# Four graph layers on eight cores: recurrent stage by graph, TensorE's input parts, squarings and layer-norm boundaries in another order

### What is the reference?

```python
# layer 2 (L1): two graph convolutions, then an LSTM over windows of p = 1, 2, 3, 4 nodes
h = relu(adj @ (x @ Wg0 + bg0)); h = relu(adj @ (h @ Wg1 + bg1))
for p in range(1, 5):
    nw = 512 // p
    wins = h[:, :nw * p].reshape(B * nw, p, 128)
    # per step: i, f, g, o = split(x_t @ Wih.T + h @ Whh.T + bias)
    #           c = sigmoid(f) * c + sigmoid(i) * tanh(g); h = sigmoid(o) * tanh(c)
    last = _lstm_last(Wih[p - 1], Whh[p - 1], bih[p - 1], bhh[p - 1], wins)
    h = h.at[:, arange(nw) * p + p - 1].set(last.reshape(B, nw, 128))
# layer 4 (L3): Laplacian product and norm ahead of attention
lam_max = eigvalsh(L)[-1] + 1e-8
h = relu(layernorm((2 * L / lam_max - I) @ x @ Wc + bc, g1, be1)); x1 = h + x
...
```

### What was edited?

On ScalarE the recurrent stage takes each cell one graph at a time: all gates, then the tanh. On TensorE graph 1's input part of a cell stands between the two graphs' hidden parts, graph 0's input part of the next cell behind graph 1's hidden part, and the common wait for both graphs at the stage's start is gone. The sixteen halves of the eight squaring blocks stand in five slots (2, 2, 4, 4, 4) instead of eight slots of two. In `halves_normed` the last half is added and measured ahead of the splits for layers 0 and 1. In the heads, graph 1's row transposes stand in the middle of its product over the neighbours.

```diff
--- before.py
+++ after.py
@@ -86,7 +86,7 @@
 
 E_BN1, E_BN2, E_LN1, E_LSTM, E_LN2 = (0, 6), (6, 10), (10, 16), (16, 24), (24, 28)
 NORMED = (4, 6)
-LSTM_HALVES = [2, 2, 2, 0, 2, 2, 2, 0, 0, 0, 0, 0, 2, 0, 2, 0, 0, 0, 0, 0]
+LSTM_HALVES = [2, 2, 4, 0, 0, 0, 4, 0, 0, 0, 0, 0, 4, 0, 0, 0, 0, 0, 0, 0]
 assert sum(LSTM_HALVES) == 2 * (E_LSTM[1] - E_LSTM[0])
 BLOCKS_BY_DVE = [E_BN1[0] + 4, E_BN1[0] + 5, E_LN1[0] + NT + 1] + list(range(*E_LSTM))
 BLOCKS_BY_ACT = [n for n in range(NT * SQUARINGS) if n not in BLOCKS_BY_DVE]
@@ -730,15 +730,10 @@
 
                 def lstm():
                     for n in range(len(CELLS)):
-
-                        gates(0, n, range(2))
-                        if n:
-                            tanh_c(1, n - 1)
-                        gates(0, n, range(2, len(GATES[n])))
-                        gates(1, n, range(2))
-                        tanh_c(0, n)
-                        gates(1, n, range(2, len(GATES[n])))
-                    tanh_c(1, len(CELLS) - 1)
+                        for k in range(OWN):
+
+                            gates(k, n, range(len(GATES[n])))
+                            tanh_c(k, n)
 
                 def layer2():
                     act_block(act, E_LN2[0])
@@ -779,10 +774,10 @@
                     act_norm_half(act, LN_L3 + 1, 0, 1)
                     act_norm_half(act, LN_L3 + 2, 1, 0)
                     rows_T_kept(0)
+                    neighbours_kept(0)
                     act_norm_half(act, LN_L3 + 3, 1, 1)
-                    neighbours_kept(0)
+                    self_kept(0)
                     rows_T_kept(1)
-                    self_kept(0)
                     neighbours_kept(1)
                     self_kept(1)
                     x1_kept(0)
@@ -1203,11 +1198,14 @@
                     x_added(layer, 1, 0)
                     half_moments(dve, ln + 1)
                     half_stats(dve, ln + 2, 1, 0)
+                    x_added(layer, 1, 1)
+                    if layer < 2:
+                        half_stats(dve, ln + 3, 1, 1)
                     half_split(layer, 0, 0)
                     half_moments(dve, ln + 2)
                     half_split(layer, 0, 1)
-                    x_added(layer, 1, 1)
-                    half_stats(dve, ln + 3, 1, 1)
+                    if layer == 2:
+                        half_stats(dve, ln + 3, 1, 1)
                     half_moments(dve, ln + 3)
                     half_split(layer, 1, 0)
                     half_split(layer, 1, 1)
@@ -1577,7 +1575,7 @@
                         t.matmul(bank(3 * k + 1), w("L1_Wg1"), aggS[:, k, :], start=False, stop=True).then_inc(g_w1, 1)
                     pe_norm(pe, NORMED[0])
 
-                def x_part(k, n, between=None):
+                def x_part(k, n):
                     p, s = CELLS[n]
                     if p == 1:
                         pe.wait_ge(hf_ok, k + 1)
@@ -1602,8 +1600,6 @@
                             if s == 0:
 
                                 last.then_inc(l_gate[k], len(gates))
-                            if between and 0 in gates:
-                                between()
 
                 def h_part(k, n):
                     p, s = CELLS[n]
@@ -1619,23 +1615,21 @@
                         pe_half(pe, E_LSTM[0] + i // 2, i % 2)
 
                 def lstm():
-                    pe.wait_ge(hf_ok, OWN)
                     for n in range(len(CELLS)):
-                        more = n + 1 < len(CELLS) and CELLS[n + 1][1] > 0
-                        if CELLS[n][1] == 0:
-                            for k in range(OWN):
+                        for k in range(OWN):
+
+                            if CELLS[n][1]:
+                                h_part(k, n)
+                                if k == 0:
+                                    x_part(1, n)
+                            else:
                                 x_part(k, n)
+                                if k == 0:
+                                    lstm_halves(2 * n)
+                            if k == 1 and n + 1 < len(CELLS) and CELLS[n + 1][1]:
+                                x_part(0, n + 1)
+                            if k == 1 or CELLS[n][1]:
                                 lstm_halves(2 * n + k)
-                            for k in range(OWN):
-                                if more:
-                                    x_part(k, n + 1)
-                        else:
-                            for k in range(OWN):
-                                h_part(k, n)
-                                if more:
-                                    x_part(k, n + 1, lambda: lstm_halves(2 * n + k))
-                                else:
-                                    lstm_halves(2 * n + k)
                     pe_norm(pe, NORMED[1])
                     for k in range(OWN):
                         pe.wait_ge(l_h[k], len(CELLS))
@@ -1686,10 +1680,9 @@
                 def heads():
 
                     neighbours(0, lambda: rows_transposed(0))
-                    rows_transposed(1)
                     self_product(0)
                     neighbour_product(0)
-                    neighbours(1)
+                    neighbours(1, lambda: rows_transposed(1))
                     self_product(1)
                     neighbour_product(1)
```

### Where does the old version spend its time?

The page is one execution under the profiler, slowest core; times in us unless marked ns, Lnnn a source line. Parts: engine busy times, 40 slices in busy tenths (PEclk is TensorE's granted clock), DMA queues, the critical chain, the costliest instruction groups (busy, mean ns, idle before and its releaser), DMA issues.

```text
span 323.6 us, 5018 instructions; the slowest of 8 cores (321.4 to 323.6 us)
## 1 busy us (share of the span) xinstructions
PE 299.9 (93%) x1661; PEld 216.9 (67%) x1661; DVE 210.9 (65%) x756; ACT 199.0 (62%) x429; POOL 91.2 (28%) x149
## 2 busy tenths in 40 slices
PE   8899999999999999899989888989996999999992
PEld 8776666766664334777457687967685875777771
DVE  0789976895477866722143544587626788799866
ACT  1658776577278885644464454668416259999850
POOL 0558886663000000310000102012003140086462
PEclk9999999999999999999999999999999999999997
DMA  7699700000000000000000000000000018600001
GB/s 180 187 321 315 293 2 2 0 0 2 0 0 0 2 2 0 0 0 2 0 0 0 2 1 0 2 1 0 3 0 0 2 38 198 156 2 0 5 1 65
DMA packets 4393, 14.43 MB, mean 45 GB/s; under 512 B 656, under 2 KB 1168, under 8 KB 3984
## 3 DMA queue, kind: packets, MB, share of 16 engines
q1 hardware_dynamic: 4368, 14.12, 15.3%
HBM read 10.45 MB, written 0.52 MB: 34 GB/s over the span
## 4 chain that ended last, share of the span: by engine, by line
PE 73%; ACT 14%; DVE 6%; DMA 3%; issue 2%; POOL 2%; POOLq 0%; DVEq 0%; ACTq 0%
PE PS L1540 9%; PE PS L1525 9%; PE PS L1601 8%; PE PS L432 7%; PE PS L434 7%; PE PS L433 7%; PE PS L497 7%; ACT SM L827 4%; ACT PT L839 4%; PE PS L1614 4%; PE PS L448 3%; DMA front<-in_front 3%; PE PS L440 2%; ACT GA L723 2%; POOL AFFINE L378 1%
## 5 line engine op out<-in xcount | busy, mean ns | idle before, releaser
L378 POOL TENSOR_TENSOR AFFINE<-VE,MHALF 128x2 f32<-128x2 f32 (+3 forms) x36 | 32.3, 898 | 94.8 <-DVE NMEAN L370 48.1
L723 ACT ACTIVATE GA<-PS,GB 128x128 f32<-128x128 f32 (+3 forms) x72 | 27.4, 425 | 26.6 <-PE PS L1614 14.2
L432 PE MATMUL PS<-mats,hnL 128*128 128x512 f32 x88 | 40.8, 463 | 1.9 <-DVE hnL L1195 1.7
L497 PE MATMUL PS<-powers 128*128 128x512 f32 x112 | 33.4, 427 | 3.9 <-ACT powers L527 2.3
L434 PE MATMUL PS<-mats,hnH 128*128 128x512 f32 x88 | 34.6, 393 | 0.0
L433 PE MATMUL PS<-mats,hnH 128*128 128x512 f32 x88 | 34.4, 391 | 0.0
L404 ACT ACTIVATE hn<-XR,AFFINE 128x128 f32<-128x128 f32 x56 | 23.1, 484 | 14.9 <-POOL AFFINE L391 14.8
L1525 PE MATMUL PS<-aggS,W 128*128 128x512 f32 x64 | 30.0, 593 | 0.0
L1540 PE MATMUL PS<-hr,W 128*128 128x512 f32 x64 | 28.8, 605 | 0.0
L680 ACT ACTIVATE hr<-H,AFF 128x512 f32<-128x512 f32 x32 | 24.2, 806 | 4.8 <-PE PS L1540 4.3
L497 PEld LDWEIGHTS PS<-powers 128*128 128x128 f32 x112 | 19.8, 189 | 10.6 <-issue 3.9
(11 more groups left out here) (272 smaller groups left out, 635.8 us busy)
## 6 DMA issues: line engine op xcount, KB each, us to landing
XR<-in_x SPq DMA_DIRECT2D x7, 512.0 KB, 11.9
W<-in_blocks SPq DMA_DIRECT2D x1, 3008.0 KB, 25.3
powers<-qk SPq DMA_DIRECT2D x12, 128.0 KB, 2.5
mats<-qk SPq DMA_DIRECT2D x12, 128.0 KB, 2.5
front<-in_front SPq DMA_DIRECT2D x1, 1112.5 KB, 8.2
adjN<-in_adjN SPq DMA_DIRECT2D x1, 1024.0 KB, 11.9
ROW<-in_rows SPq DMA_DIRECT2D x1, 704.0 KB, 16.9
X<-in_x SPq DMA_DIRECT2D x1, 512.0 KB, 9.0
```

What stands on the lines that cost most here:

```text
L378: g.tensor_tensor(ln_of(RSTD, j), ln_of(VE, j), MHALF[:, 0:LN_TILES[j]], ALU.pow).then_inc(ln_rstd, 1)
L432: t.matmul(ps, low[:, m, :], matH[:, m, :], start=start and m == 0, stop=False)
L497: last = t.matmul(bank(EIG[n % 2]), eig_src(s)[:, m, r * P:(r + 1) * P], eig_src(s)[:, m, :], start=m == 0, stop=m == NT - 1 and s >= DOUB ...
L723: a.activation(GA[:, k, gate, 0:width], gate_bank(k, n, gate), ACT.Tanh if gate == 2 else ACT.Sigmoid, bias=GB[:, 4 * (p - 1) + gate:4 * ( ...
```

### What were the times without the change?

| | before |
|---|---|
| median of 3 runs | 325.81 us (325.69 to 326.13) |
| profiled execution | 325.36 us; span of its slowest core 323.6 us |
| busy over the span | PE 93%, PEld 67%, DVE 65%, ACT 62%, POOL 28% |
| chain that ended last | PE 73%, ACT 14%, DVE 6%, DMA 3% |

### Did it help?

The edit saved 3.5% of the run time.

The changed kernel takes 314.19 us (median of 4 runs, 314.11 to 314.37), the kernel before 325.75 us (325.28 to 326.13): 0.9648 of the time, 95% interval 0.9633 to 0.9662, so 11.6 us less. The forecast was 315.5 us with a range of 312.5 to 319.5 us. The chip has a slower state that falls on some executions: one run of four in the last experiment (358.98 us) and one of the kernel before beside it (351.80 us) were in it and are left out here.

What follows compares the result with a forecast made beforehand. TensorE bounds the recurrent stage wherever it has work, lacking only the hidden state at the ends of each window length. 325.8 - 8.5 (recurrent waits) - 1.7 (heads) gave about 315.6 us; predicted 315.5 us, range 312.5 to 319.5 us.

Steps and rivals of the forecast that it cites:

- The recurrent term: Recurrent stage: of at most 10.5 us of waiting, 8.5 us gone, including about 0.5 us from the earlier start.
- The earlier start on graph 0: Start of the recurrent stage: about 0.5 us won, counted within the 8.5 us of waits gone.
- ScalarE's loop: Recurrent stage, 170 columns: each graph's loop takes an estimated 2.0 us on ScalarE, less than TensorE's 2.3 us per turn.
- The rival for a slower kernel: Recurrent stage: 20 turns run one after the other, some 7 us longer, kernel about 331 us; slower given 0.03.
- The heads: Heads: without graph 1's row transposes making TensorE and VectorE wait ahead of graph 0's products, about 1.7 us less.
- The layer-norm boundaries: First two layers: the layer-norm reordering counted as nothing.

Runs made afterwards that it cites:

- the last experiment: The changed kernel with both ScalarE's order of before and the old list of the squarings' places put back: 320.84 us, 0.9863 of before.

### Why was the prediction right, and where its sizes were off?

**The main cause.** The forecast held that TensorE bounds the recurrent stage and lacks only the next hidden state at the ends of each window length, and that the new order on ScalarE and TensorE brings it in time. The runs bear this out. The stage, from the first product of the last convolution to the first transposes, fell from 60.6 to 51.5 us, 9.1 of the 11.6 us won. In the kernel before, graph 0's tanh of the cell state stood on ScalarE behind gates of graph 1 that needed later TensorE products, and graph 1's tanh behind the next gates of graph 0. TensorE's listed waits in the stage came to 6.3 us, 3.7 us of them for a hidden state at such an end; they are 0.2 us now. With ScalarE's order alone changed the kernel took 319.73 us in place of 325.54 us beside it; with that order alone put back in the changed kernel it took 320.11 us in place of 314.19 us. Both rivals, that ScalarE's order or that TensorE's is the whole cause, would have asked for a difference near 9 us or near none. TensorE's order with the squarings, added to ScalarE's, took it from 319.73 to 315.55 us. The squarings' places alone, put back in the changed kernel, cost 0.4 us (314.58 us), so most of that is TensorE's order.

**A wait that the forecast did not name.** The longest single wait of TensorE before, 1.6 us, was for none of these hidden states: a squaring waited for VectorE to move an older squaring block out of PSUM. It went with the order, not with the squarings' places: with the old places put back it stayed away, and with ScalarE's old order put back it returned (1.46 us at 166.93 us), where VectorE's move stands behind a late hidden state of graph 1.

**The recurrent term, 8.5 us forecast.** The traces show 9.1 us, and that it came so near is in part luck. The forecast priced the stage's products at 46.4 us of the 56.9 us from the first input part to the transposes, took the other 10.5 us for waiting, and let 2.5 us of this stand. The products cost 2.0 us more: from 155.47 us to 203.92 us on the timeline after it is 48.4 us, with 0.2 us of waiting. The 24 products that open the windows of three and four nodes read every third or fourth element and take 0.22 us each where 0.14 and 0.12 us were counted, by start distances some 1.8 us more in all; the packed ones at 128 columns take 0.11 us, some 1.2 us less; the one-node parts and squarings (13.2 us, not 12.6) and the trace of the matrix with the wait ahead of it (0.7 us, not counted) make up the rest. So 56.9 - 48.4 = 8.5 us of waits went, where 8.0 us were counted. The earlier start on graph 0, forecast at 0.5 us, is worth 0.7 us: from the last convolution's first product (timeline) to the first input part 157.02 - 153.30 = 3.7 us before, 155.47 - 152.47 = 3.0 us now.

**ScalarE's loop.** The forecast estimated that one graph's gates, cell state and tanh hold ScalarE for 2.0 us at 170 columns, less than the 2.3 us that TensorE's products for a turn take. That order is right. At 184.48 us and 186.79 us two hidden parts start 2.31 us apart, with TensorE never waiting, while ScalarE waits for TensorE in each turn:

```profile
185.26 1.28 ACT L723 ACTIVATE GA<-PS,GB 128x170 f32<-128x170 f32 x4 [0.20 <-PE PS L1610]
```

Without these 0.20 us ScalarE's turn is about 2.1 us. At 128 columns the margin is gone. The chain after, from one graph's tanh to the other's:

```profile
195.60 0.31 ACT TC L729
195.91 0.55 ACT GA L723 x2
...
196.48 0.29 DVE IG L1235
196.78 0.27 DVE FC L1237
...
197.06 0.30 DVE CC L1238
...
197.39 0.31 ACT TC L729
```

From one tanh to the next is 1.79 us (197.39 - 195.60), and TensorE's turn there is 1.78 us as well (hidden parts at 195.18 and 196.96 us). The chain has left TensorE and runs through ScalarE and VectorE; by it, a further cut of TensorE's work would win nothing in that part, which no run tried. The rival for a slower kernel, turns that follow one another without overlap, did not come about. It was priced at some 7 us; its own figures, 20 turns of 2.0 + 1.15 us, make 63 us, 6 us over the 56.9 us.

**The heads, 1.7 us forecast, 1.4 us measured.** The forecast was that graph 1's row transposes, which stood in front of graph 0's products, no longer make TensorE and VectorE wait. With the recurrent stage alone changed the kernel took 315.55 us, 1.36 us more than with the heads and boundaries changed too. VectorE's step on graph 0's product, ahead of the moments, did come 1.8 us earlier in the traces, counted from the first transposes (252.56 - 213.93 = 38.6 us before, 240.79 - 203.92 = 36.9 us now), but graph 1's four transposes, which filled part of the wait before, now cost some 0.4 us inside its product over the neighbours. This term was over-sized by that.

**The layer-norm boundaries, forecast at nothing.** Behind the recurrent stage, from the first transposes to the next layer's first product, it was 219.52 - 213.93 = 5.6 us and is 209.60 - 203.92 = 5.7 us. The boundary ahead of the stage shows no gain either: the eight cores begin the last convolution between 151.2 and 153.3 us before, between 151.1 and 152.5 us now, and between 151.3 and 152.7 us with the recurrent stage alone changed.

**What the sum missed.** This is where the forecast fell short. The traces give 9.1 + 1.4 = 10.5 us, the medians 11.6 us. The forecast took the 325.8 us of before as if every core ran like core 7, the one it read, and the time is that of the slowest core. Two things set the cores apart. The first is the clock. In the profiled execution before, two cores lost time that core 7 did not. Core 2, before (window, length, busy us and instructions of PE, PEld, DVE, ACT, POOL, then the granted clock):

```profile
209.00:212.00 3.00, 1.70 (x12) 1.38 (x12) 2.39 (x15) 2.32 (x10) 0.00 (x0) 1.00 0.00 0
212.00:214.00 2.00, 2.00 (x8) 1.71 (x9) 1.68 (x10) 0.31 (x1) 0.00 (x0) 0.54 0.00 0
214.00:216.00 2.00, 2.00 (x9) 1.67 (x8) 1.67 (x10) 0.78 (x2) 0.90 (x2) 0.61 0.00 0
216.00:218.00 2.00, 2.00 (x9) 1.30 (x9) 0.63 (x4) 1.47 (x5) 0.90 (x2) 1.00 0.01 4
```

After the waits between 209 and 212 us, where TensorE was busy 1.70 us of 3, the granted clock is 0.54 and 0.61 over 2 us each: between 212 and 216 us it fell to the lower level (1.2 GHz). The Trainium skill, "TensorE: Matmul & The Clock Gate", section "What's actually happening", describes a gate between the clock of 2.4 GHz and the array that passes half of the pulses or all, by how busy the array was before. The 0.54 and 0.61 of this trace agree with a fall to half. Core 3 has its low stretch from 195 us on, after the waits ahead of the four-node windows. The cores' spans and mean clocks, before:

```profile
core 2: 323.5 us, clock 0.991
core 3: 323.5 us, clock 0.992
...
core 7: 323.6 us, clock 0.994
```

In this execution the falls did not set the time: core 7, whose clock stayed up, is the slowest. It is late by the second thing, the start: it begins the last convolution at 153.30 us, latest of the eight, and the slowest core of the changed kernel at 152.47 us. These 0.8 us are, within 0.1 us, what parts the spans' difference, 323.6 - 312.4 = 11.2 us, from 10.5 us, and nothing in the change is seen to cause them.

In other runs the falls likely did count. In the changed kernel's trace no core falls between 20 us and 300 us, nor in the traces of the five experiments. In seven other runs of the kernel before, 324.51 to 326.26 us, five have a slowest core with a mean clock of 0.992, as low as that of the cores that fell here; in the changed kernel's four runs no core is below 0.993. Over the seven, the median of the slowest core's span is 323.8 us, and 322.9 us if the cores at 0.992 and below are left out. The changed kernel's is 312.45 us, 10.45 us below that. So the last us is likely the fallen clock of some cores; no run isolated it, and that the waits bring the falls is not shown, as the other cores had like waits and kept their clock.

### What carries over to other kernels?

The following is drawn from this kernel alone. When two independent chains share in-order engines, keep each chain's steps together on the engine that is not the bottleneck, even if it then sits through another engine's work (here 5.8 us by itself): a step of chain A behind one of chain B that needs the bottleneck's later work ties the two together. On the bottleneck, put the products that wait for nothing (here the other chain's input part) between the dependent ones, at the last steps too, and judge what there is to win by distances between starts, not by idle time or by busy share.

### What did the runs show of the hardware?

- TensorE's granted clock fell to half on two of eight cores of the kernel before (core 2 from 212 to 216 us, behind waits of 0.8 us and 0.4 us), and cost these cores 1.4 and 0.5 us: from the last convolution's first product to the third layer's first product on h1F (L1670) they took 80.5 and 79.6 us, the other six 79.0 to 79.1 us. The others had like waits there and no fall.
- An input part that reads LG at every third or fourth element costs TensorE more than its width: six products take 1.34 us at 170 columns (174.34 us, in the chain after) and 1.36 us at 128 (188.10 us), 0.22 us each, where packed ones take 0.14 us at 170 columns (1.15 us for eight) and 0.11 us at 128 (0.89 us for eight, 195.18 to 196.07 us). No run changed the spacing alone.
- The waits that the profile lists for TensorE in the recurrent stage fell by 6.1 us (6.3 to 0.2 us), the stage by 9.1 us.
